# Node stage of a graph network behind its attention pass: seven chunks on three engines instead of whole-table passes on VectorE

### Which function is being tuned?

```python
x_proj = (x @ W_gat.T).reshape(N, H, C)
e = leaky_relu(a_src[src] + a_dst[dst])        # edges and self loops
alpha = _segment_softmax(e, dst, N)
agg = segment_sum(alpha[:, :, None] * x_proj[src], dst)
out = agg.reshape(N, 128) + bias + x @ W_skip.T
x = layernorm(x + elu(out))
```

### Which lines change?

The node stage goes chunk by chunk, seven groups at a time. GpSimd multiplies each chunk's own rows with their weights and adds them to the sums. VectorE divides, adds the skip rows, takes the ELU's parts and the sums; ScalarE takes the exponentials, the squares of the centred rows (the centring is an operand of the activation), the normalised rows and the first bf16 part. The heads' four products become one instruction with a four-dimensional view. The bias is added in the setup, by one more TensorE product of one row with ones for each group. The self-loop scores lie in another buffer.

```diff
+                    o = PS[:, 6 + g % 2, 0:2 * P + 2 * H]
+                    nc.tensor.matmul(o, proj_xT[:, c % 2, g % 2, :], proj_w, start=True, stop=False, skip_group_check=True)
+                    nc.tensor.matmul(o[:, P + 2 * H:], ones[0:1, :], rows[0:1, 0, :], start=False, stop=True, skip_group_check=True).then_inc(s_proj, 1)
...
+            pool.wait_ge(s_reload, 4)
+            for k in range(LIN):
+                at = slice(k * LIN, (k + 1) * LIN)
+                own, total = TA[:, at, 0:P], ACC[:, at, 0:P]
+                nc.gpsimd.tensor_tensor(by_head(own), by_head(own), each_head(selfs[:, 3, at, :]), ALU.mult).then_inc(s_pool, 1)
+                pool.wait_ge(s_pool, 2 * k + 2)
+                nc.gpsimd.tensor_tensor(total, total, own, ALU.add).then_inc(s_pool, 1)
...
-            serve(TC, TC, ACT.Exp)
+            for n in range(LIN + 1):
+                if n < LIN:
+                    serve(TC[:, rows_at(n), :], TC[:, rows_at(n), :], ACT.Exp)
+                if n:
+                    request()
+                    for g in range((n - 1) * LIN, n * LIN):
+                        ins = nc.scalar.activation(TB[:, g, :], X[:, g, :], ACT.Square, bias=stat[:, 0, g:g + 1])
+                    ins.then_inc(s_arep, 1)
             norm()
             serve(dinv[:], dinv[:], ACT.Sqrt)
+            request()
+            for n in range(LIN):
+                for g in range(n * LIN, (n + 1) * LIN):
+                    ins = nc.scalar.activation(X[:, g, :], X[:, g, :], ACT.Identity, scale=stat[:, 3, g:g + 1], bias=stat[:, 1, g:g + 1])
+                ins.then_inc(s_normed, 1)
+                act.wait_ge(s_normed, n + 1)
+                nc.scalar.copy(part_table(parts)[:, rows_at(n), 0, :], X[:, rows_at(n), :]).then_inc(s_arep, 1)
...
             link(v.tensor_tensor(ACC[:, :, P:P + H], ACC[:, :, P:P + H], selfs[:, 3], ALU.add))
-            for h in range(H):
-                block_h = TA[:, :, h * C:(h + 1) * C]
-                link(v.tensor_tensor(block_h, block_h, selfs[:, 3, :, h:h + 1].to_broadcast([P, G, C]), ALU.mult))
-            link(v.tensor_tensor(ACC[:, :, 0:P], ACC[:, :, 0:P], TA[:, :, 0:P], ALU.add))
             link(v.tensor_scalar(ACC[:, :, P:P + H], ACC[:, :, P:P + H], 1e-16, None, ALU.add))
             link(v.reciprocal(ACC[:, :, P:P + H], ACC[:, :, P:P + H]))
-            for h in range(H):
-                link(v.tensor_tensor(TC[:, :, h * C:(h + 1) * C], ACC[:, :, h * C:(h + 1) * C], ACC[:, :, P + h:P + h + 1].to_broadcast([P, G, C]), ALU.mult))
-            link(v.tensor_tensor(TC, TC, row(0), ALU.add))
-            link(v.tensor_tensor(TB, TB, TC, ALU.add))
-            link(v.tensor_scalar(TC, TB, 0.0, None, ALU.min))
-            ask()
-            link(v.tensor_scalar(TC, TC, -1.0, None, ALU.add))
-            link(v.scalar_tensor_tensor(out=TC, in0=TB, scalar=0.0, in1=TC, op0=ALU.max, op1=ALU.add))
-            dve.wait_ge(s_x, 64)
-            link(v.tensor_tensor(X[:], X[:], TC, ALU.add))
-            layernorm(X[:], TC)
...
+            def attention_rows(k):
+                at = rows_at(k)
+                total = ACC[:, at, 0:P]
+                dve.wait_ge(s_pool, 2 * k + 3)
+                link(v.tensor_tensor(by_head(total), by_head(total), each_head(ACC[:, at, P:P + H]), ALU.mult))
+                link(v.tensor_tensor(TB[:, at, :], TB[:, at, :], total, ALU.add))
+                link(v.tensor_scalar(TC[:, at, :], TB[:, at, :], 0.0, None, ALU.min))
+
+            def residual_rows(k):
+                at = rows_at(k)
+                link(v.scalar_tensor_tensor(out=TC[:, at, :], in0=TB[:, at, :], scalar=0.0, in1=TC[:, at, :], op0=ALU.max, op1=ALU.add))
+                link(v.scalar_tensor_tensor(out=X[:, at, :], in0=TC[:, at, :], scalar=-1.0, in1=X[:, at, :], op0=ALU.add, op1=ALU.add))
+                link(v.tensor_reduce(stat[:, 0, at], X[:, at, :], AX.X, ALU.add))
+                link(v.tensor_scalar(stat[:, 0, at], stat[:, 0, at], -1.0 / P, None, ALU.mult))
+            for n in range(LIN + 2):
+                if n < LIN:
+                    attention_rows(n)
+                    exped[n] = post()
+                if 1 <= n <= LIN:
+                    replied(exped[n - 1])
+                    residual_rows(n - 1)
+                    squared[n - 1] = post()
+                if n >= 2:
+                    replied(squared[n - 2])
+                    link(v.tensor_reduce(stat[:, 1, rows_at(n - 2)], TB[:, rows_at(n - 2), :], AX.X, ALU.add))
...
-            link(v.tensor_copy(x_parts[:, :, 0, :], X[:]))
-            link(v.tensor_tensor(sums, X[:], x_parts[:, :, 0, :], ALU.subtract))
-            link(v.tensor_copy(x_parts[:, :, 1, :], sums))
-            link(v.tensor_tensor(x_parts[:, :, 2, :], sums, x_parts[:, :, 1, :], ALU.subtract))
+            for k in range(LIN):
+                at = rows_at(k)
+                replied(inverted + 1 + k)
+                rest_of = ACC[:, at, 0:P]
+                link(v.tensor_tensor(rest_of, X[:, at, :], x_parts[:, at, 0, :], ALU.subtract))
+                link(v.tensor_copy(x_parts[:, at, 1, :], rest_of))
+                link(v.tensor_tensor(x_parts[:, at, 2, :], rest_of, x_parts[:, at, 1, :], ALU.subtract))
```

More of the change, by code:

```diff
@@ L37 @@
 LIN = 7
+SELFS = 7800
 UNIT = 3
@@ L279, in gnn @@
         rest = unit_tile(above, HID)
-        selfs = tc[:, 0:4 * G * H].rearrange("p (k g h) -> p k g h", k=4, g=G)
+        selfs = work[:, SELFS:SELFS + 4 * G * H].rearrange("p (k g h) -> p k g h", k=4, g=G)
         node_top = top_half(node_ad[:].rearrange("p g a -> p (g a)")).rearrange("p (g a) -> p g a", g=G)
@@ L395, in gnn @@
         s_fsc = sem("scaled_rows_ready")
+        s_normed = sem("first_rows_normalised")
         s_frec = sem("final_deviation_inverted")
@@ L414, in gnn @@
         block = ctx.enter_context(nc.Block())
-        NW = 13 + 10
+        NW = 13 + 9
         x_in = A["x"]
@@ L467, in run_batches, with by_head, each_head @@
                         fn(bodies - 1, q - lag + in_body)
+        def by_head(tile):
+            return tile.rearrange("p g (h c) -> p g h c", h=H)
+        def each_head(weights):
+            return weights.unsqueeze(3).to_broadcast([P, LIN, H, C])
         PLACE = (0, 2, 1, 3)
@@ L562, in _ @@
                 sp.dma_start(wts[:, n, :], A[w]).then_inc(s_first, 16)
+            sp.dma_start(rows[:, 0, :], A["L0_bias"].partition_broadcast(P)).then_inc(s_first, 16)
             for n, b in enumerate(("att_src", "att_dst")):
@@ L592, in _ @@
                 sp.dma_start(wts[h * DE:(h + 1) * DE, 13, :], A["L3_W1"][2 * P:2 * P + DE]).then_inc(s_in, 16)
-            for n, b in ((0, "L0_bias"), (3, "L1_b"), (4, "L2_b1"), (5, "L2_b2"), (6, "L3_b1"), (7, "L3_b2"),
+            for n, b in ((3, "L1_b"), (4, "L2_b1"), (5, "L2_b2"), (6, "L3_b1"), (7, "L3_b2"),
                          (8, "L3_bg"), (9, "L3_bt"), (10, "gamma"), (11, "beta")):
@@ L954, in project_rows @@
                         pe.wait_ge(s_pout, g - 1)
-                    nc.tensor.matmul(PS[:, 6 + g % 2, 0:2 * P + 2 * H], proj_xT[:, c % 2, g % 2, :], proj_w, start=True, stop=True).then_inc(s_proj, 1)
+                    o = PS[:, 6 + g % 2, 0:2 * P + 2 * H]
+                    nc.tensor.matmul(o, proj_xT[:, c % 2, g % 2, :], proj_w, start=True, stop=False, skip_group_check=True)
+                    nc.tensor.matmul(o[:, P + 2 * H:], ones[0:1, :], rows[0:1, 0, :], start=False, stop=True, skip_group_check=True).then_inc(s_proj, 1)
             for c in range(WCH + 1):
@@ L1305, in _, with rows_at, request @@
             serve(selfs[:, 3], selfs[:, 3], ACT.Exp)
-            serve(TC, TC, ACT.Exp)
+            def rows_at(k):
+                return slice(k * LIN, (k + 1) * LIN)
+            def request():
+                requests[0] += 1
+                act.wait_ge(s_areq, requests[0])
+            for n in range(LIN + 1):
[6 more added lines that the diff above has]
+                    ins.then_inc(s_arep, 1)
             norm()
             serve(dinv[:], dinv[:], ACT.Sqrt)
+            request()
[5 more added lines that the diff above has]
+                nc.scalar.copy(part_table(parts)[:, rows_at(n), 0, :], X[:, rows_at(n), :]).then_inc(s_arep, 1)
             def scale_sums(u, n):
@@ L1402, in _ @@
             run_batches(act, ((0, store_features), (1, silu), (1, edge_onehot)), gates=True)
-            def rows_at(k):
-                return slice(k * LIN, (k + 1) * LIN)
             def scale_edge_sums(k):
@@ L1484, in ask, with post, replied @@
                 dve.wait_ge(s_arep, asked[0])
[L1486 to L1493, removed]
-                ask()
[L1495 to L1499, removed]
+            def post():
+                asked[0] += 1
+                dve.sem_inc(s_areq, 1)
+                return asked[0]
+            def replied(n):
+                dve.wait_ge(s_arep, n)
             v.memset(dst_in[:, CH - 1, :], NO_NODE).then_inc(s_fill, 1)
@@ L1604, in window_keys @@
```

(39 more changed lines are left out.)

### What did one profiled run look like?

The page is one execution under the profiler, slowest core; times in us unless marked ns, Lnnn a source line. Parts: engine busy times, 40 slices in busy tenths (PEclk is TensorE's granted clock), DMA queues, the critical chain, the costliest instruction groups (busy, mean ns, idle before and its releaser), DMA issues.

```text
span 5660.3 us, 133100 instructions
## 1 busy us (share of the span) xinstructions
PE 4352.8 (77%) x30664; PEld 3627.1 (64%) x30665; DVE 3274.5 (58%) x10233; ACT 2389.6 (42%) x6892; POOL 3346.8 (59%) x3402
## 2 busy tenths in 40 slices
PE   3588888788878888719999997777777777777774
PEld 2366666666666666608888996666666666666663
DVE  6788888888888888792222344444444444444446
ACT  2344444444444444301221013555555555555556
POOL 4677777777777777500000005777777777777770
PEclk9555555555555555559999998888888888888886
DMA  3344444444444444322224654444444444444443
GB/s 110 96 98 96 99 98 96 98 99 96 99 98 96 97 100 96 76 40 80 85 85 149 222 175 121 110 110 110 108 111 110 111 109 110 109 110 110 111 104 95
DMA packets 558830, 599.12 MB, mean 106 GB/s; under 512 B 321695, under 2 KB 429048, under 8 KB 558569
## 3 DMA queue, kind: packets, MB, share of 16 engines
q1 hardware_dynamic: 450059, 370.81, 23.6%
q0 software_dynamic: 108512, 225.86, 17.4%
HBM read 531.69 MB, written 64.58 MB: 105 GB/s over the span
## 4 chain that ended last, share of the span: by engine, by line
POOL 32%; PE 31%; issue 18%; DVE 11%; DMA 3%; DVEq 3%; ACT 2%; POOLq 1%; SPq 0%; ACTq 0%
POOL work L840 27%; PE PS L1058 13%; PE PS L1031 8%; POOL work L820 4%; PE PS L985 4%; DMA work<-tab_proj,idx 2%; DVE ACC L1753 2%; DVE region L1694 1%; PE PS L1016 1%; PE PS L998 1%; DVEq L885 1%; POOL work L785 1%; ACT X L1280 1%; PE PS L1112 1%; DMA work<-pairs_pad,window_tile 0%
## 5 line engine op out<-in xcount | busy, mean ns | idle before, releaser
L840 POOL DMA_INDIRECT work<-tab_ps,idx x1664 | 1578.3, 948 | 1578.7 <-DMA tab_ps<-region 1071.9
L820 POOL DMA_INDIRECT work<-tab_proj,idx x1664 | 1704.0, 1024 | 524.9 <-issue 487.0
L1031 PE MATMUL PS<-work,X 128*128 128x138 f32 x3328 | 1004.6, 457 | 263.2 <-DVE ACC L1753 257.6
L1031 PEld LDWEIGHTS PS<-work,X 128*128 128x128 f32 x3328 | 798.1, 323 | 450.1 <-DVE ACC L1753 227.5
L1192 PE MATMUL PS<-work,region 128*128 128x128 f32 x3328 | 579.7, 328 | 365.6 <-DVE ACC L2095 284.9
L2078 DVE TENSOR_TENSOR PS<-work,PS 128x512 f32<-128x512 f32 x416 | 289.3, 695 | 967.2 <-DMA work<-tab_ps,idx 920.6
L1192 PEld LDWEIGHTS PS<-work,region 128*128 128x128 f32 x3328 | 500.8, 231 | 407.6 <-DVE ACC L2095 377.5
L985 PE MATMUL PS<-region 128*128 128x98 bf16 x3328 | 742.5, 359 | 3.0
L1058 PE MATMUL PS<-region,work 128*128 128x384 bf16 (+1 forms) x4802 | 561.5, 280 | 131.8 <-DVEq L1942 129.2
L1390 ACT ACTIVATE work<-PS 128x512 f32<-128x512 f32 x416 | 248.4, 597 | 929.1 <-DVE PS L2078 910.5
L1058 PEld LDWEIGHTS PS<-region,work 128*128 128x128 fp8e4 x4802 | 510.6, 158 | 172.4 <-issue 133.4
(11 more groups left out here) (373 smaller groups left out, 5554.3 us busy)
## 6 DMA issues: line engine op xcount, KB each, us to landing
work<-adj SPq DMA_DIRECT2D x147, 784.0 KB, 4.2
X<-place_rows SPq DMA_DIRECT2D x208, 256.0 KB
work<-place_rows SPq DMA_DIRECT2D x208, 256.0 KB
work<-in_edge_attr SPq DMA_DIRECT2D x1664, 32.0 KB
adj<-X SPq DMA_DIRECT2D x416, 98.0 KB, 1.7
work<-tab_proj,idx POOLq DMA_INDIRECT x1664, 2.6
work<-tab_ps,idx POOLq DMA_INDIRECT x1664
gate_rows<-dst_parts SPq DMA_DIRECT2D x49, 192.0 KB
```

What stands on the lines that cost most here:

```text
L820: nc.gpsimd.indirect_dma_start(out=rows_in[:, k, 0:XW], out_offset=None, in_=tab_proj, in_offset=bass.IndirectOffsetOnAxis(ap=idx[:, k % U ...
L840: nc.gpsimd.indirect_dma_start(out=edge_got[:, q, PLACE[j], :], out_offset=None, in_=tab_ps, in_offset=bass.IndirectOffsetOnAxis(ap=idx[:, ...
L1031: mm = nc.tensor.matmul(message_bank(j), D[:, k % 8, :], rows_in[:, k, :], start=True, stop=True)
```

### What were the times without the change?

| | |
|---|---|
| time, median of 3 | 5664.35 us (5663.58 to 5668.07) |
| the profiled execution's own time | 5662.48 us |
| its span in the trace | 5660.3 us |
| busy: TensorE matmuls | 4352.8 us (77%) |
| busy: VectorE | 3274.5 us (58%) |
| busy: ScalarE | 2389.6 us (42%) |
| busy: GpSimd | 3346.8 us (59%) |
| mean granted TensorE clock | 0.723 |

### What was predicted before the run?

VectorE alone was taken to bound the kernel behind the attention pass; its stage would end at 2512, plus 13 for exclusion 2525, against 2553.8: 29 us gained, less 3 for the setup, 26 us, giving 5638 us, range 5622 to 5655.

### What happened to the run time?

The edit hardly moved the run time (+0.27%).

| | before | after |
|---|---|---|
| time, median | 5664.22 us (5662.27 to 5668.27, 10 runs) | 5681.12 us (5679.66 to 5684.73, 10 runs) |
| span of the profiled execution | 5660.3 us | 5679.3 us |

The ratio is 1.0027, with an interval of 1.0019 to 1.0036: slower by about 17 us, where 26 us of gain had been forecast.

What follows compares the result with a forecast made beforehand.

Steps and rivals of the forecast that it cites:

- the 49 bias products in the setup: Setup, on TensorE: 20 to 40 us if all were exposed, most hidden, so 3 us counted.
- the price of these products: Setup: one of 128 columns is about half of a projection's two pieces at 385 to 809 ns, so 0.4 to 0.8 us.
- A delay in the setup goes whole into the end: Setup: the 3 us counted for bias products were subtracted whole from the 29 us gain, leaving 26 us.
- VectorE bounds the node stage, and work taken off its chain shortens it: Behind the attention pass: VectorE alone bounds, TensorE idles 129.20 us, and everything taken off the chain shortens the kernel one for one.
- a gain of 29 us: Node stage: its end was put at 2525 against 2553.8, before the setup's 3 us were taken off.
- the exclusion: Node stage: GpSimd and VectorE's two-operand passes exclude each other, adding up to 27 us; chance one in two, 13 us counted.
- VectorE's chunks and the variance: Node stage: VectorE keeps six passes at 6.69 and one at 3.43 us up to the variance, 44 us.
- seven-fold starts: Node stage: starting VectorE's passes seven times, chunk by chunk, adds about 4 us.
- ScalarE's normalisation: Node stage's end: seven rows at 0.17 us and a cast take about 2.2 us a chunk; the part takes 22 us.
- the last replies and the root: Node stage, between the variance and the normalisation: they take 4 us.
- GpSimd's pace: Node stage: 0.96 us to three times that per 896-column pass; at twice, fourteen take 27 us, VectorE waiting 4 us.
- The forecast's slow case: Whole kernel: GpSimd three times slower or worse, VectorE's passes wholly excluded, 20 us exposed in setup: about 5680 us; slower: 0.06.

### Why was the prediction wrong?

**The main cause: a bias product of one row among projections of 128 rows.** The forecast counted 3 us for the 49 bias products in the setup; they cost 28 to 33. With the product left out of the changed kernel (the bias added nowhere), the time was 5648.2 us instead of 5681.1; put alone into the kernel before, it made 5688.2 us of 5665.3, although a pass of 6.7 us on VectorE was left out there; and with the same products made from 128 rows (the identity times the bias on all partitions) the changed kernel took 5652.2 us.

**The step that failed** was the price of these products and how much of it is hidden: "ScalarE waited only 10.0 us for this line [...] in a stretch of 76 us [...]; most is hidden, and I count 3 us", the line being the projection. Two things were wrong in it. First, the price. It was taken from the columns, 0.4 to 0.8 us. A group's projection and product took 1.74 to 1.90 us on TensorE with the one-row product and 0.67 us with the 128-row product. The port by which TensorE takes in weights was idle for 0.68 us ahead of each of the 49 one-row loads, 33.2 us in all, while a load of 128 rows ran under the projection ahead of it; with the products in pairs there were 25 such gaps and 16.9 us, and the projection ended 12.9 us earlier. A product of 64 rows had the same 49 gaps and 33.2 us in the run that was traced. The Trainium skill, "TensorEngine Tiling (Array Packing)", Key Properties, says that changing the tiling mode drains TensorE; the gaps agree with it if fewer rows make another mode, which no run here shows.

Second, the slack. How long ScalarE waits tells how late TensorE was, not how much it could still take. TensorE's own row told that: 51.56 us busy of 100 between 60 and 160 us. A pair of groups had 3.1 us there (76.6 us for 25 pairs), and with the products TensorE needed 4.33 us for it, pair after pair; the last product began at 181.7 us where the last projection had begun at 153.2. The slack alone would not have given the forecast away: with products of 128 rows TensorE was busy for 58.58 us in that stretch, 7.0 more than before, and the kernel was 4 us slower with them than with none (5652.2 against 5648.2 us, not clear of noise), near the 3 us that had been counted.

**A delay in the setup goes whole into the end.** The forecast took its 3 us off one for one, and that was right: the attention pass began 25.8 us later on TensorE (221.33 against 195.53 us), ended 28.2 us later, and nothing gave it back. The runs' attention passes differ by up to 5 us among themselves, which covers the 2.4 us between the two figures.

**VectorE bounds the node stage, and work taken off its chain shortens it.** Right in kind: from the copy of the counts to the neighbour sums it takes 118.2 instead of 131.3 us. The other traces with these chunks and GpSimd's help have 117.6 to 118.6 us. The forecast had a gain of 29 us; 13.1 came. The missing 16 us are in these terms (9.4, 7.2, -2.8 and 2.3 us, the exclusion being part of the first):

- VectorE's chunks and the variance were put at 61 us (44 for seven whole-table passes, 4 for their seven-fold starts, 13 in case GpSimd's and VectorE's passes exclude each other); they took 70.8 us (2467.93 to 2538.74). A chunk's pass takes 1.09 us and the next starts 1.12 us after its start, where a seventh of the long pass is 0.96: some 7 us for 42 passes, where 4 had been counted for all starts. Short instructions (0.77 us to the next start where 0.49 was counted, and 0.32 where nothing was) made some 4 us more, the exclusion 2, a last wait for ScalarE's squares 1.
- The exclusion itself was a chance of one in two in the forecast, and counted 13 us. The trace bears it out: while GpSimd ran, eleven of VectorE's instructions took 14.7 us more in all than the same ones undisturbed. Three of the eleven have one operand: two passes over a chunk took 2.25 and 2.00 us where 0.63 is undisturbed, and a short one 0.63 for 0.17. With the own rows done by VectorE instead, its passes cost 14 x 1.12 = 15.7 us and the time was the same, 5681.5 against 5681.1 us. GpSimd's help was worth 0.8 us of the stage, no more than the stage varies among the traces. The Trainium skill, "SBUF — State Buffer", Who interferes with whom, says that passes with two operands and GpSimd block each other while a reduction does not: the reduction beside GpSimd's pass took 1.09 us, so the trace agrees.
- ScalarE's normalisation was put at 22 us, with 0.17 us from one group to the next; with a scale and a bias for each partition the groups started 0.39 us apart and a chunk took 3.7 us with its cast, and the part lasted 29.2 us (2539.94 to 2569.10).
- For the last replies and the root 4 us were counted, and 1.2 us passed (2538.74 to 2539.94).
- VectorE waited 6.20 us for x ahead of its first chunk, 2.3 us beyond GpSimd's first chunk (2463.65 + 1.95 = 2465.60). The whole-table order had needed x later and did not wait.
- GpSimd's pace was guessed well: its undisturbed passes took 1.69 to 1.95 us, about twice 0.96, and VectorE had to wait 3.7 us for the first two, where 4 were counted.

**The forecast's slow case was near by luck.** It named about 5680 us, and 5681.1 came, but its conditions were others: GpSimd at three times VectorE's pace or worse (it ran at about twice), VectorE wholly shut out (14.7 us, not the whole gain of 42), and 20 us in the setup (28 came).

The account of the two profiles: +28.2 us up to the node stage, -13.1 in it, +3.9 behind it, makes the spans' +19.0; the medians differ by 16.9. Nearly all of the 3.9 us lie between the neighbour sums' first product and the next layer's first fetch of rows on GpSimd: 889.9 us before and 893.6 after. Over the eight traces it was 890 to 897 us, so this is spread between runs and not shown to be the change's.

**Gaps, columns and clock.** The gaps are not the whole of the one-row product's cost: with it, the projection's pieces took 647 ns and started 0.44 us apart, with 128 rows 388 ns and 0.22 us (two in 0.61 us): twice as slow, the lower of the clock's two levels (1.2 GHz) against the upper (2.4 GHz). But the lower level alone does not make the delay. With no bias product, 11 of 24 pairs of projections ran at it as well (four pieces in 1.97 us), such a pair could be followed by the next after 2.40 us, within the 3.1 us that a pair had, and nothing was late: the last projection began at 149.2 us. An estimate from the three timings at this level, 2.40 us without the products, 3.74 us with one change of rows in a pair and 4.33 us with two: a change to one row and back costs about 0.6 us, the products' columns about 0.75 us a pair. With the columns alone a pair would need some 3.15 us and hardly be late; the two changes make it 4.33.

**What stays open.** Whether the lower level came from the gaps was not tried apart from them; with half of the gaps it was still the lower one. What a change of rows costs at the upper level no trace shows: with products of 64 rows, five of ten runs took about 15 us less than the other five, and only one of the slower ones was traced.

### What carries over to other kernels?

A TensorE product with fewer rows than its neighbours is not priced by its columns: make it of the same number of rows, even with an identity, or put several such products behind one another. Whether an engine has room for more is read from its own busy time in that stretch, not from the waits of the engine behind it, and it helps only with a price for the new work that was measured beside such neighbours. Elementwise work given to GpSimd while VectorE runs its own passes may bring nothing: compare the stretch of VectorE's passes with what they would cost if it did the work itself.

### What did the runs show of the hardware that was not expected?

The granted clock can read 1.00 in a stretch whose rows are those of the lower level. From 200 to 500 us, before and after (the columns as above; the granted clock is 0.51 and 1.00):

```profile
200.00:500.00 300.00, 236.95 (x1203) 187.39 (x1201) 240.62 (x790) 140.05 (x449) 229.62 (x226) 0.51 0.43 101
```

```profile
200.00:500.00 300.00, 218.59 (x1107) 172.67 (x1107) 232.16 (x741) 130.75 (x418) 230.82 (x228) 1.00 0.39 100
```

TensorE's busy time for one instruction is 0.197 us in both (236.95 / 1203 and 218.59 / 1107). In the kernel after, the clock reads 1.00 from the start until the first fall that the trace records, beyond 500 us. So the durations, not the granted clock, told the level in the setup: 647 ns for a projection's piece with the one-row product, 388 ns with 128 rows.
